# Splitting the transposed probabilities: ACT and DVE from PSUM in place of SBUF copies and GpSimd

### What is the reference?

```python
h = patches @ W.T + b                                  # 64 images, 196 tokens, 192 channels
q, k, v = split(layernorm(h) @ qkv_w.T)                # 12 heads of 16
p = softmax(q @ k.T + take(q @ rpe_w, bucket))         # 196 x 196 for each head
h = h + (p @ v) @ proj_w.T + proj_b
h = h + shared(layernorm(h)) + routed(layernorm(h))    # square(relu(x @ w1)) @ w2, gated
```

### What was edited?

ACT rounds both halves straight from PSUM into `probs_th`; DVE subtracts this from the same PSUM bank into `probs_tl`. POOL has no part in it any more, `probs_t` is gone (the masks, loaded through it, get a buffer of their own), and PE may write the transpose bank again when DVE has read it.

```diff
@@ gpsimd
-            def low_probs(U, jt):
-
-                pool.wait_ge(probst_in, 2 * U + jt + 1)
-
-                if jt == 0 and U >= 2:
-                    pool.wait_ge(pv_done, U - 1)
-                if jt == 1:
-
-                    pool.tensor_tensor(probs_th[:, U % 2, jt, :], probs_t[:, jt, :],
-                                       one[:].to_broadcast([HALF, PT]), ALU.mult).then_inc(probs_high_ready, 1)
-
-                    pool.wait_ge(probs_high_ready, U + 1)
-                pool.tensor_tensor(probs_tl[:, U % 2, jt, :], probs_t[:, jt, :],
-                                   plain(probs_th[:, U % 2, jt, :]), ALU.subtract).then_inc(probs_low_ready, 1)
...
@@ scalar, probst_out(U, jt)
                 act.wait_ge(probst_ready, 2 * U + jt + 1)
-                if jt == 0:
-
-                    if U >= 2:
-                        act.wait_ge(pv_done, U - 1)
-                    nc.scalar.copy(probs_th[:, U % 2, jt, :], bank[PROBT][0:HALF, 0:PT])
-
-                if U >= 1:
-                    act.wait_ge(probs_low_ready, 2 * (U - 1) + jt + 1)
-                nc.scalar.copy(probs_t[:, jt, :], bank[PROBT][0:HALF, 0:PT]).then_inc(probst_in, 1)
+                if jt == 0 and U >= 2:
+                    act.wait_ge(pv_done, U - 1)
+                nc.scalar.copy(probs_th[:, U % 2, jt, :], bank[PROBT][0:HALF, 0:PT]).then_inc(probs_high_ready, 1)
...
@@ vector
+            def low_probs(U, jt):
+
+                dve.wait_ge(probs_high_ready, 2 * U + jt + 1)
+                low_part(probs_tl[:, U % 2, jt, :], bank[PROBT][0:HALF, 0:PT], probs_th[:, U % 2, jt, :]).then_inc(probs_low_ready, 1)
+
...
                 if S < ALL_UNITS:
                     bias(S, 0)
+                if 0 <= S - PROBT_LAG < ALL_UNITS:
+                    low_probs(S - PROBT_LAG, 0)
...
                 if S not in QK_FIRST_AT and s not in EARLY_RESULTS:
                     short_results()
+                if 0 <= S - PROBT_LAG < ALL_UNITS:
+                    low_probs(S - PROBT_LAG, 1)
@@ tensor, probs_transposed(U, jt)
                 if U or jt:
-                    pe.wait_ge(probst_in, 2 * U + jt)
+                    pe.wait_ge(probs_low_ready, 2 * U + jt)
```

More of the change, by code:

```diff
@@ L184, in vit_kernel @@
         minus_half = sb("minus_half", [HALF, TILES])
-        one = sb("one", [HALF, 1])
         x = sb("x", [128, TILES, KX, HALF])
@@ L209, in vit_kernel @@
         inv_sum = sb("inv_sum", [HALF, TILES, 2, HEADS])
-        probs_t = sb("probs_t", [HALF, 2, 2 * TOKENS])
+        masks_in = sb("masks_in", [HALF, NEAR * TOKENS])
         probs_th = sb("probs_th", [HALF, 2, 2, 2 * TOKENS], f32r)
@@ L275, in vit_kernel @@
             sem("scores_ready"), sem("scores_in"), sem("biased"), sem("max_ready"), sem("probs_ready"))
-        probst_ready, probst_in, probs_high_ready, probs_low_ready = (
-            sem("probst_ready"), sem("probst_in"), sem("probs_high_ready"), sem("probs_low_ready"))
+        probst_ready, probs_high_ready, probs_low_ready = (
+            sem("probst_ready"), sem("probs_high_ready"), sem("probs_low_ready"))
         pv_done, o_in = sem("pv_done"), sem("o_in")
@@ L302, in vit_kernel @@
         masks_raw = [o[0:HALF].rearrange("q g t -> q (g t)")[:, 2 * VD:2 * VD + NEAR * TOKENS],
-                     probs_t[:].rearrange("q j t -> q (j t)")[:, 0:NEAR * TOKENS]]
+                     masks_in[:]]
         w_qo = w_proj[:].rearrange("q g c -> q (g c)")[:, 0:2 * CD].rearrange("q (c n) -> q c n", c=2)
@@ L408, in _ @@
             pool.memset(minus_half[:], -0.5).then_inc(constants_set, 1)
-            pool.memset(one[:], 1.0).then_inc(constants_set, 1)
             pool.memset(v[:].bitcast(f32), 0.0).then_inc(constants_set, 1)
-            pool.wait_ge(constants_set, 3)
+            pool.wait_ge(constants_set, 2)
             pool.wait_ge(masks_raw_in, 16 * len(mask_loads))
@@ L500, in _ @@
                 now = planned(TILES_AT, S)
[L501 to L507, removed]
+                for tile in now:
                     gated_square(*tile)
@@ L1220, in tile_products @@
                     pe.wait_ge(o_in, ALL_UNITS // 2)
-                    pe.wait_ge(probst_in, 2 * ALL_UNITS)
+                    pe.wait_ge(probs_low_ready, 2 * ALL_UNITS)
                 before = RT * f + i - (2 if spread_out(f, i - 1) else 1)
@@ L1348, in _ @@
             pe.wait_ge(bias_w_in, 3)
-            pe.wait_ge(constants_set, 3)
+            pe.wait_ge(constants_set, 2)
             v_products(0, 0)
```

### What did one profiled run look like?

One profiled execution on the slowest core, in us unless ns is written; L12 is line 12 of the kernel. 1 busy time (PEld: TensorE's weight loads), 2 busy tenths in 40 slices (PEclk: granted clock), 3 DMA queues, 4 the chain that ended last, 5 costly groups with the idle time before them and its releaser, 6 DMA issues.

```text
span 548.2 us, 7981 instructions; the slowest of 8 cores (526.6 to 548.2 us)
## 1 busy us (share of the span) xinstructions
PE 474.7 (87%) x2578; PEld 381.7 (70%) x2578; DVE 408.3 (74%) x1028; ACT 270.6 (49%) x853; POOL 266.6 (49%) x291
## 2 busy tenths in 40 slices
PE   8794967977875999997989989979968799998997
PEld 6663856855764777785968767858857578775776
DVE  1549999999999997849599998494899981533122
ACT  0146655776573664464466765454646554121111
POOL 4223866565463453364483655363756267331121
PEclk9895978985585655596988995877979599986799
DMA  7950100000000000000000000000000000000000
GB/s 227 306 204 1 45 23 23 2 1 0 1 2 0 1 1 1 0 1 1 2 1 0 2 2 22 1 1 2 0 1 1 2 22 1 1 0 23 0 1 23
DMA packets 6638, 13.00 MB, mean 24 GB/s; under 512 B 1324, under 2 KB 3472, under 8 KB 6340
## 3 DMA queue, kind: packets, MB, share of 16 engines
q1 hardware_dynamic: 6596, 12.49, 7.5%
HBM read 11.28 MB, written 1.20 MB: 23 GB/s over the span
## 4 chain that ended last, share of the span: by engine, by line
DVE 46%; PE 45%; ACT 2%; issue 2%; SPq 2%; DMA 2%; POOL 1%; DVEq 0%; ACTq 0%
DVE probs L808 30%; PE bank L1035 15%; PE bank L1257 12%; DVE neg_max L816 4%; PE bank L1139 3%; PE bank L1121 3%; DVE xn L751 3%; PE bank L1234 3%; PE bank L1171 2%; DMA x<-in_x 2%; PE bank L1104 2%; PE bank L1049 1%; SPq L377 1%; DVE stats L727 1%; PE bank L1105 1%
## 5 line engine op out<-in xcount | busy, mean ns | idle before, releaser
L808 DVE SCALAR_TENSOR_TENSOR probs<-masks,v_raw,probs 98x140 f32<-98x140 uint8 (+2 forms) x576 | 247.0, 500 | 4.5 <-ACT probs L580 4.4
L490 POOL TENSOR_TENSOR probs_tl<-probs_t,probs_th 98x392 fp32r<-98x392 f32 x96 | 101.2, 1056 | 27.8 <-ACT probs_t L605 23.9
L486 POOL TENSOR_TENSOR probs_th<-probs_t,one 98x392 fp32r<-98x392 f32 x48 | 45.9, 957 | 138.1 <-ACT probs_t L605 138.1
L1257 PE MATMUL bank<-w_out,hid 128*98 128x192 f32 (+1 forms) x448 | 103.5, 388 | 0.0
L588 ACT ACTIVATE probs<-probs,neg_max 98x196 f32<-98x196 f32 x192 | 87.6, 470 | 22.9 <-DVE neg_max L816 22.9
L1257 PEld LDWEIGHTS bank<-w_out,hid 128*98 128x98 f32 (+1 forms) x448 | 83.8, 198 | 12.7 <-issue 9.5
L1035 PE MATMUL bank<-x2t,w_fc 128*128 128x392 f32 (+1 forms) x280 | 86.8, 428 | 0.0
L1121 PE MATMUL bank<-ident,probs 98*98 98x98 f32 x384 | 61.3, 292 | 10.3 <-ACT probs_t L605 7.5
L1139 PE MATMUL bank<-probs_th,v 98*128 98x196 f32 x192 | 58.7, 333 | 13.0 <-ACT o L613 13.0
L1035 PEld LDWEIGHTS bank<-x2t,w_fc 128*128 128x128 f32 (+1 forms) x280 | 55.0, 214 | 19.6 <-issue 19.1
L605 ACT COPY probs_t<-bank 98x392 f32<-98x392 f32 x96 | 47.6, 496 | 39.7 <-PE bank L1121 39.6
(11 more groups left out here) (109 smaller groups left out, 660.7 us busy)
## 6 DMA issues: line engine op xcount, KB each, us to landing
x<-in_x SPq DMA_DIRECT2D x16, 294.0 KB, 7.4
hid<-in_w_fc SPq DMA_DIRECT2D x1, 1792.0 KB, 13.6
w_out<-in_w_out SPq DMA_DIRECT2D x1, 1344.0 KB
out<-x SPq DMA_DIRECT2D x4, 294.0 KB
probs<-in_w_qk SPq DMA_DIRECT2D x1, 768.0 KB, 8.1
w_tok<-in_w_tok SPq DMA_DIRECT2D x1, 576.0 KB, 4.2
h<-in_selectors SPq DMA_DIRECT2D x2, 168.0 KB
w_proj<-in_w_proj SPq DMA_DIRECT2D x1, 288.0 KB
```

Source lines behind the costliest of these rows:

```text
L486: pool.tensor_tensor(probs_th[:, U % 2, jt, :], probs_t[:, jt, :], one[:].to_broadcast([HALF, PT]), ALU.mult).then_inc(probs_high_ready, 1)
L490: pool.tensor_tensor(probs_tl[:, U % 2, jt, :], probs_t[:, jt, :], plain(probs_th[:, U % 2, jt, :]), ALU.subtract).then_inc(probs_low_read ...
L808: nc.vector.scalar_tensor_tensor(out=sc[:, half, lo:hi], in0=masks[:, half, m, lo:hi], scalar=diff[:, 2 * img + half, at:at + 1], in1=sc[: ...
L1257: last = nc.tensor.matmul(bank[Y[b]][0:HALF, (t % 2) * C:(t % 2 + 1) * C], tile[:, t * HALF:(t + 1) * HALF], w_out[0:rows, j, :], start=Fa ...
```

### How fast was the old version?

| what | before |
|---|---|
| time, median of 3 runs | 546.87 us (543.66 to 549.45) |
| profiled execution, span of the slowest core | 548.2 us (cores 526.6 to 548.2) |
| busy PE / DVE / ACT / POOL | 474.7 / 408.3 / 270.6 / 266.6 us |
| chain that ended last | DVE 46%, PE 45%, line 808 on DVE alone 30% |
| POOL line 490 (low parts, 96) and line 486 (rounding, 48) | 101.2 and 45.9 us |
| ACT line 605 (copies to `probs_t`, 96) | 47.6 us |
| DVE busy in 40 us, from 40 / 80 / 120 / 160 us on | 39.44 / 39.79 / 39.59 / 39.30 |
| the same from 200 / 240 / 280 / 320 / 360 / 400 / 440 us on | 26.62 / 33.83 / 39.40 / 30.03 / 29.56 / 39.29 / 19.84 |

### Did it help?

Slower: a run takes 2.6% more time than it did.

The changed kernel takes 561.47 us (median of 4 runs, 559.55 to 565.35); the kernel before took 548.16 us beside it. The ratio is 1.0263 with a 95% interval of 1.0172 to 1.0354: about 2.6% slower, where the forecast was 533 us. Some runs are a few per cent slower at a lower granted clock on some cores, so the time of the kernel before that stands beside an experiment is the median without these runs, and leaving them out of the other times would move none by more than 0.8 us.

What follows compares the result with a forecast made beforehand. DVE was taken as the bound in some 30 of 48 units: 1.8 us gained less 1.13 us of subtractions, net about 0.7 us each, 20 us less, with 6 us given back to waits: 533 us, 8 in 10 for 514 to 552.

Steps and rivals of the forecast that it cites:

- GpSimd slows DVE's masked additions, and taking its work away returns that time.: In units where DVE is the bound, removing three GpSimd operations was to return 1.8 us per unit, at most 2.3.
- DVE's two subtractions cost 1.13 us per unit where DVE is the bound, 34 us in all.: Two PSUM subtractions added to DVE, 0.56 us each, 1.13 us per unit, in some 30 of 48 units.
- I take 6 us for these waits: DVE waiting for unit S-2's transposes in its slot S, and the transpose bank freed only after DVE's read: 6 us lost.
- The other side of the forecast, 575 us.: Strongest slower case: GpSimd work mostly hides, DVE pays 1.13 us in 30 units plus waits; slower by over 1%: 0.19.
- In the other units TensorE sets the pace and nothing is gained.: Units outside the some 30 of 48 where DVE is the bound: TensorE sets the pace, no gain.

### Why was the prediction wrong?

The main cause of the slower kernel: since the change, the subtraction is a step of DVE's own program, DVE waits there for PE's transpose and ACT's rounding, and PE waits with its next transpose until DVE has read the one PSUM bank. With as much DVE work at the same places, but without these two waits, the kernel took 513.9 us; with both it took 560.1 us, which is the changed kernel's time (561.5 us). The two waits cost 46 us. About half of this is PE standing idle, and the other half the same products at a lower granted clock: on the slowest cores PE was busy for 467.9 us without the waits and for 490.5 us with them. Against before, less GpSimd work (with one ACT copy per unit less) gives back 66 us, DVE's added work takes 32 us and the waits 46 us: 548 - 66 + 32 + 46 = 560 us. These steps are differences of measured times in a row, so they must add up to the kernel with both waits; what they show is that this kernel takes as long as the changed one.

Point by point:

- **GpSimd slows DVE's masked additions, and taking its work away returns that time.** Right, and 12 us too small. The prediction took 1.8 us per unit in 30 units, 54 us. With the subtraction left out and nobody waiting the kernel fell from 547.9 to 482.0 us, and the additions from 247.0 to 167.3 us busy. The 66 us also hold one ACT copy per unit less; PE's waits for GpSimd's low parts were only 1.1 us before.
- **DVE's two subtractions cost 1.13 us per unit where DVE is the bound, 34 us in all.** Right. As much unused work at the same places cost 31.9 us, and the subtractions in the changed kernel took 561 ns each, where the forecast had 0.56 us.
- **Some of it is given back by waits; "I take 6 us for these waits".** This is the step that failed. The mechanism was named, that DVE waits inside its own slot where it used to run ahead, and that the bank is free only after DVE has read it; but the 6 us rested on no row, and the waits measured 46 us. The forecast of 533 us with 46 in place of 6 is 573 us, and less the 12 us that the smaller GpSimd work gave beyond the forecast, 561 us.
- **Where the size came from.** The two waits had been thought of as two small costs, each by itself. By itself PE's wait costs little (513.6 against 513.9 us, or some 6 us by the ratios to the kernel before) and DVE's 15.8 us (or 21). Together they cost 46.2 us (or 45), 18 to 31 us more than the sum of both. The reading, seen at single places and not counted over all units, is this: while DVE does not wait for PE, PE's waits for it do not build up. Once DVE is held by PE's long products it arrives late with its other work still ahead of it, PE is held in turn at its next transpose, and the next unit begins late on both. In the changed kernel's trace one such turn is seen whole: 5.52 us of PE's projection hold DVE for 1.58 us, and then DVE's residual, statistics and additions hold PE for 4.81 us.
- **Not the length of DVE's piece.** With the subtraction cut to 4 of 392 columns and all waits kept, the kernel took 524.4 us, 42 us above the one without work and waits. So the waits cost about the same with a short piece as with a long one.
- **The other side of the forecast, 575 us.** It had the waits on TensorE's long products between the two transposes in it, "a few" more for them, but wanted GpSimd's work to have been mostly hidden, which it was not. Its sum was not given: the 34 us of subtractions on 547 us make 581 before any wait, so the 575 us hold a return that is not named.
- **"In the other units TensorE sets the pace and nothing is gained."** Not quite, as far as the whole kernel shows: with the subtraction left out PE was busy for 446.5 us with as many products in place of 474.7 us, at a granted clock of 0.85 to 0.88 in place of 0.793 to 0.822 (the cores' means). So PE's products gained too; in which units was not tried.

How the cost beyond the two single ones divides between PE's wait before the transposes and the one before the values was not tried.

### What carries over to other kernels?

Before a step is moved to another engine, ask where in that engine's program it will stand, what it will wait for there, and who will wait for it: an engine that ran ahead of the others loses its lead when it is given a step in the middle of their chain. Cost the pair of waits as a loop, not as two delays; if the step has to stand between two engines, a copy that frees the buffer early can be worth its own cost (543.3 us with the copy, 561.5 us without). The work a change removes and adds can be read from rows, here to within 12 us and 2 us, but a wait that does not exist yet has no row, and a guess for it should be the widest term of the sum.

### What did the runs show of the hardware?

GpSimd holds DVE's masked additions, which read two SBUF tensors each, and leaves the maxima and the subtractions from PSUM alone. The rows per operation (minimum, median and maximum in ns) show it. In the kernel before, the additions and the maxima of the same data:

```profile
L808 DVE SCALAR_TENSOR_TENSOR probs<-masks,v_raw,probs x576: 302/330/1932, 37.2 to 448.5; 98x140 f32<-98x140 uint8 x96, 98x112 f32<-98x112 uint8 x96
```

```profile
L816 DVE TENSOR_REDUCE neg_max<-probs x96: 540/547/556, 43.1 to 449.2; 98x2 f32<-98x392 f32 x96
```

and the subtraction with one operand in PSUM (the changed kernel), then with both in SBUF (where ACT copied them):

```profile
L731 DVE TENSOR_TENSOR probs_tl<-bank,probs_th x96: 546/562/568, 53.9 to 466.9; 98x392 fp32r<-98x392 f32 x96
```

```profile
L734 DVE TENSOR_TENSOR probs_tl<-probs_t,probs_th x96: 546/559/1323, 50.9 to 453.1; 98x392 fp32r<-98x392 f32 x96
```

The medians of the two subtractions agree; only the one with two SBUF operands has instances of up to 1323 ns. The Trainium skill, in "SBUF — State Buffer", section "Who interferes with whom", says that a DVE instruction with two SBUF inputs contends with GpSimd's reads, that one with at most one SBUF input outside the two-port modes does not, and that `tensor_reduce` never does on trn2. By that rule these four rows come out as they do.

Two SBUF tensors are not the only such form here. The normalisation, with one SBUF tensor and two scalars per partition, also has single instances far above its median in the kernel before:

```profile
L751 DVE TENSOR_SCALAR xn<-h,moments,rstd x32: 366/373/2865, 23.3 to 478.8; 98x192 f32<-98x192 f32 x32
```

Idle time in a group's row is no price. The kernel in which PE alone waited showed 31.4 us of PE idle before the transposes, released by DVE, and took about as long as the one without that wait; with both waits it was 39.7 us, and the kernel was 46 us slower.

PE's busy time follows its granted clock, and half of what the waits cost came that way. These are the slowest cores of the four kernels with the unused DVE work, all with 2578 products; the rest is the span less PE's busy time:

| kernel | span, us | PE busy, us | rest, us | granted clock |
|---|---|---|---|---|
| nobody waits | 512.1 | 467.9 | 44.2 | 0.807 |
| PE waits for DVE | 511.9 | 459.4 | 52.5 | 0.823 |
| DVE waits for ACT and PE | 530.6 | 478.2 | 52.4 | 0.794 |
| both wait | 558.6 | 490.5 | 68.1 | 0.774 |

Busy time times granted clock is 378 to 380 us in every row. Of the 46.5 us between the first row and the last, 22.6 us are longer products at the lower clock and 23.9 us idle time of PE. Idle time alone does not bring the clock down: where only PE waited, PE was idle for 8.3 us more than where nobody did, and the clock was not lower.

At the place in the changed kernel where PE stood idle for 4.81 us until DVE had subtracted (161 to 165.7 us), the granted clock was 0.97 before and 0.50, the lower of the two levels (1.2 GHz), behind it (the view by windows; columns: window, its length, then busy us and count of PE, PEld, DVE, ACT and POOL, PEclk, DMA share, GB/s):

```profile
150.00:155.00 5.00, 5.00 (x25) 4.43 (x25) 4.57 (x15) 3.88 (x14) 1.04 (x3) 0.50 0.01 3
155.00:161.00 6.00, 5.92 (x49) 5.45 (x47) 4.39 (x14) 1.69 (x5) 0.00 (x0) 0.97 0.00 0
161.00:165.70 4.70, 0.00 (x0) 0.00 (x0) 4.62 (x17) 2.81 (x12) 2.84 (x2) 0.63 0.00 0
165.70:172.00 6.30, 5.24 (x29) 4.53 (x30) 6.26 (x20) 2.71 (x8) 0.00 (x0) 0.50 0.00 1
```

The four transposes took 0.54 us just before the idle time and 0.89 us just after it. That the idle time brought the clock down here is not shown: it was 0.50 from 150 to 155 us as well, where PE was busy all the time.
